# Moving the per-head normalisation of q and k from GpSimd to VectorE in a fused attention and FFN layer

## The edit

The four operations that normalise q, and the four that normalise k, go from GpSimd to VectorE: subtract the mean (f32, one value for each head, broadcast), multiply by the reciprocal deviation (the same form), multiply by gamma, add beta (both 128x1024 bf16). They stand at the same place of the program, now in VectorE's list. The waits of the statistics on GpSimd go, and the transposes of the normalised tiles wait on VectorE.

```diff
-        def seg_stats(t, half, bigap, vPE_mm, eps, pl_wait):
+        def seg_stats(t, half, bigap, vPE_mm, eps):
...
             W("vector", "sPE", vPE_mm)
-            W("vector", "sPL", pl_wait)
             vDV_cp = INC("vector", "sDV", lambda e, b=bigap: e.tensor_copy(
                 out=zzb.ap(), in_=b))
...
                 vPE_qtr = transpose_group(
                     lambda c, tm1=tm1: n_q.ap()[:, c * 128:(c + 1) * 128],
-                    NCH, [("sPL", vPL_qap[tm1])], "q")
+                    NCH, [("sDV", vDV_nq[tm1])], "q")
...
             if t < NT:
-                W("gpsimd", "sAC", vAC_rsq)
-                W("gpsimd", "sPE", vPE_qtr_d.get(t - 1, 0))
-                W("gpsimd", "sDV", vDV_reps)
+                W("vector", "sAC", vAC_rsq)
+                W("vector", "sPE", vPE_qtr_d.get(t - 1, 0))
...
-                OP("gpsimd", lambda e, mu_b=mu_b, zz3=zz3, nq3=nq3:
+                OP("vector", lambda e, mu_b=mu_b, zz3=zz3, nq3=nq3:
                    e.tensor_tensor(out=nq3, in0=zz3, in1=mu_b,
                                    op=ALU.subtract))
-                OP("gpsimd", lambda e, rs_b=rs_b, nq3=nq3:
+                OP("vector", lambda e, rs_b=rs_b, nq3=nq3:
                    e.tensor_tensor(out=nq3, in0=nq3, in1=rs_b, op=ALU.mult))
-                OP("gpsimd", lambda e: e.tensor_mul(
+                W("vector", "sDV", vDV_reps)
+                OP("vector", lambda e: e.tensor_mul(
                     n_q.ap(), n_q.ap(), reps["gq"].ap()))
-                vPL_qap[t] = INC("gpsimd", "sPL", lambda e: e.tensor_add(
+                vDV_nq[t] = INC("vector", "sDV", lambda e: e.tensor_add(
                     n_q.ap(), n_q.ap(), reps["bq"].ap()))
...
             if t < NT:
-                W("gpsimd", "sAC", vAC_rsk)
-                W("gpsimd", "sPE", vPE_ktr_d.get(t - 1, 0))
+                W("vector", "sAC", vAC_rsk)
+                W("vector", "sPE", vPE_ktr_d.get(t - 1, 0))
...
-                OP("gpsimd", lambda e: e.tensor_mul(
+                OP("vector", lambda e: e.tensor_mul(
                     n_k.ap(), n_k.ap(), reps["gk"].ap()))
-                vPL_kap[t] = INC("gpsimd", "sPL", lambda e: e.tensor_add(
+                vDV_nk[t] = INC("vector", "sDV", lambda e: e.tensor_add(
                     n_k.ap(), n_k.ap(), reps["bk"].ap()))
```

More of the change, by code:

```diff
@@ L309, in build_nc @@
         vS_xres, vPE_xtr_d, vAC_out_d, vPL_h1_d, sO_d = {}, {}, {}, {}, {}
-        vDV_h0_d, vAC_y0_d, vPL_qap, vPL_kap = {}, {}, {}, {}
+        vDV_h0_d, vAC_y0_d = {}, {}
         vPE_qtr_d, vPE_ktr_d, vDV_nq, vDV_nk = {}, {}, {}, {}
@@ L727, in build_nc @@
                 vPE_qkv_q[t] = qkv_wave(t, 0)
-                mu, rs, vAC_rsq, vDV_cpq = seg_stats(
-                    t, 0, big1.ap(), vPE_qkv_q[t], 1e-5,
-                    vPL_kap.get(t - 1, 0))
+                mu, rs, vAC_rsq, vDV_cpq = seg_stats(t, 0, big1.ap(),
+                                                     vPE_qkv_q[t], 1e-5)
                 G["big1"], G["big1k"] = vDV_cpq, "sDV"
@@ L765, in build_nc @@
                 vPE_qkv_k[t] = qkv_wave(t, 2)
-                mu2, rs2, vAC_rsk, vDV_cpk = seg_stats(
-                    t, 1, big1.ap(), vPE_qkv_k[t], 1e-5, vPL_qap.get(t, 0))
+                mu2, rs2, vAC_rsk, vDV_cpk = seg_stats(t, 1, big1.ap(),
+                                                       vPE_qkv_k[t], 1e-5)
                 G["big1"], G["big1k"] = vDV_cpk, "sDV"
@@ L772, in build_nc @@
                     lambda c: n_k.ap()[:, c * 128:(c + 1) * 128], NCH,
-                    [("sPL", vPL_kap[tm1])], "k")
+                    [("sDV", vDV_nk[tm1])], "k")
                 vPE_ktr_d[tm1] = vPE_ktr
@@ L796, in build_nc @@
                     [128, 16, 64])
-                OP("gpsimd", lambda e, mu2_b=mu2_b, zz3=zz3, nk3=nk3:
+                OP("vector", lambda e, mu2_b=mu2_b, zz3=zz3, nk3=nk3:
                    e.tensor_tensor(out=nk3, in0=zz3, in1=mu2_b,
                                    op=ALU.subtract))
-                OP("gpsimd", lambda e, rs2_b=rs2_b, nk3=nk3:
+                OP("vector", lambda e, rs2_b=rs2_b, nk3=nk3:
                    e.tensor_tensor(out=nk3, in0=nk3, in1=rs2_b, op=ALU.mult))
-                OP("gpsimd", lambda e: e.tensor_mul(
+                OP("vector", lambda e: e.tensor_mul(
                     n_k.ap(), n_k.ap(), reps["gk"].ap()))
-                vPL_kap[t] = INC("gpsimd", "sPL", lambda e: e.tensor_add(
+                vDV_nk[t] = INC("vector", "sDV", lambda e: e.tensor_add(
                     n_k.ap(), n_k.ap(), reps["bk"].ap()))
```

## The program it belongs to

```python
qkv = (x @ W_qkv + b_qkv).reshape(b, s, 3, H, D).transpose(2, 0, 3, 1, 4)  # H=16, D=64
q, k, v = (qkv[0], qkv[1], qkv[2])
q = _layernorm(q, q_gamma, q_beta)      # over the 64 features of a head
k = _layernorm(k, k_gamma, k_beta)
scores = jnp.einsum('bhqd,bhkd->bhqk', q, k) / math.sqrt(D)
masked = (col > row) | (row - col >= WINDOW)          # WINDOW=512
attn = jax.nn.softmax(jnp.where(masked, -jnp.inf, scores), axis=-1)
out = attn @ v -> (b, s, e) @ W_out + b_out
x = _layernorm(x + out)
x = _layernorm(x + ffn(x))   # RMS norm, int8 quantisation of x, @ w_int8.T * scale, bias
```

## The kernel as it stood

| | |
|---|---|
| Time, median of 3 runs (lowest to highest) | 1896.13 us (1895.28 to 1904.8) |
| The profiled execution: its time, its span on the slowest core | 1892.76 us, 1891.2 us |
| Spans of the 8 cores | 1878.1 to 1891.2 us |
| Busy: VectorE, TensorE matmul, GpSimd, ScalarE | 905.8 us (48%), 849.9 us (45%), 618.3 us (33%), 404.8 us (21%) |
| Mean granted TensorE clock | 0.659 |
| Chain that ended last, by engine | VectorE 38%, TensorE 25%, issue 11%, GpSimd 11%, ScalarE 7%, DMA 4% |

### One profiled run, no edit

How to read it: one execution, slowest core, us unless ns; L and a number is a source line. 1 busy time by engine, 2 the same in 40 slices (tenths; PEclk the granted TensorE clock), 3 DMA queues, 4 the chain that set the end, 5 groups by cost and what they waited for, 6 DMA issues and landing times.

```text
span 1891.2 us, 20920 instructions; the slowest of 8 cores (1878.1 to 1891.2 us)
## 1 busy us (share of the span) xinstructions
PE 849.9 (45%) x5096; PEld 427.6 (23%) x5096; DVE 905.8 (48%) x1873; ACT 404.8 (21%) x849; POOL 618.3 (33%) x409
## 2 busy tenths in 40 slices
PE   0143335526354454536444453635545453644621
PEld 0011112212122222213232322313222221332300
DVE  2121242463646546363645536364654636475455
ACT  0000021121222222122222212122222212332211
POOL 0003343333332614344351524344261424442200
PEclk9996666667666575756657575756657575656565
DMA  9420000000010000001010000101000000000000
GB/s 154 89 61 6 6 1 6 6 12 6 1 29 1 23 6 23 6 1 29 1 28 1 23 6 1 29 1 29 1 23 6 23 1 1 24 23 1 23 11 23
DMA packets 11807, 35.10 MB, mean 19 GB/s; under 512 B 1322, under 2 KB 1450, under 8 KB 11690
## 3 DMA queue, kind: packets, MB, share of 16 engines
q0 software_dynamic: 4480, 12.59, 4.3%
q1 hardware_dynamic: 7210, 21.17, 3.3%
HBM read 37.97 MB, written 8.39 MB: 25 GB/s over the span
## 4 chain that ended last, share of the span: by engine, by line
DVE 38%; PE 25%; issue 11%; POOL 11%; ACT 7%; DMA 4%; DVEq 2%; another core or an unknown queue 2%; ACTq 0%; POOLq 0%; SPq 0%
PE big L331 8%; PE big L823 5%; PE ptp L186 3%; PE big L853 3%; DVE probsT L196 3%; ACT probs L445 3%; POOL probs L451 2%; DMA rci<-w 2%; PE avp L477 2%; DVE zzb L350 2%; DVE lar L548 2%; POOL n_q L754 2%; DVE arena L360 2%; DVE fence L172 2%; DVE negC L438 2%
## 5 line engine op out<-in xcount | busy, mean ns | idle before, releaser
L451 POOL TENSOR_TENSOR probs<-probs,mask4s 128x640 bf16<-128x640 bf16 (+4 forms) x256 | 328.1, 1282 | 950.7 <-ACT probs L445 938.4
L186 PE MATMUL ptp<-idents,probs 128*128 128x128 bf16 x1120 | 160.2, 302 | 494.1 <-DVE probsT L196 224.1
L331 PE MATMUL big<-wqkvb,xfm 128*128 128x512 bf16 x768 | 226.0, 461 | 47.1 <-DVE vtm L714 29.6
L186 PEld LDWEIGHTS ptp<-idents,probs 128*128 128x128 bf16 x1120 | 100.2, 130 | 580.6 <-issue 580.1
L196 DVE COPY probsT<-ptp 128x640 bf16<-128x640 bf16 (+4 forms) x256 | 115.1, 450 | 75.5 <-PE ptp L186 53.7
L350 DVE CAST zzb<-big 128x1024 bf16<-128x1024 f32 x32 | 39.2, 1225 | 232.9 <-POOL n_q L760 141.9
L477 PE MATMUL avp<-vtm,probsT 128*128 128x65 bf16 x1120 | 106.7, 241 | 57.5 <-ACT araw L490 26.8
L357 ACT ACTIVATE sqqk<-zzb 128x1024 bf16<-128x1024 bf16 x32 | 33.8, 1057 | 450.6 <-DVE zzb L350 450.6
L445 ACT ACTIVATE probs<-scp,negC 128x640 bf16<-128x640 f32 (+4 forms) x128 | 93.1, 728 | 164.5 <-DVE fence L172 134.8
L823 PE MATMUL big<-woutb,afm 128*128 128x512 bf16 x256 | 91.3, 520 | 77.2 <-DVE afm L196 77.2
L331 PEld LDWEIGHTS big<-wqkvb,xfm 128*128 128x128 bf16 x768 | 85.5, 115 | 176.0 <-issue 126.4
(11 more groups left out here) (119 smaller groups left out, 1411.2 us busy)
## 6 DMA issues: line engine op xcount, KB each, us to landing
xres<-x SPq DMA_DIRECT2D x16, 512.0 KB, 4.5
out<-x1b SPq DMA_DIRECT2D x16, 512.0 KB, 2.9
wqkvb<-wqkv POOLq DMA_DIRECT2D x1, 6144.0 KB, 43.7
rci<-w SPq DMA_DIRECT2D x16, 256.0 KB, 2.8
xbf<-x POOLq DMA_DIRECT2D x16, 256.0 KB, 4.2
woutb<-wout POOLq DMA_DIRECT2D x1, 2048.0 KB, 55.6
mask4s<-mask SPq DMA_DIRECT2D x1, 160.0 KB
idents<-ident SPq DMA_DIRECT2D x1, 32.0 KB
```

The costliest lines, as they stand in the source:

```text
L186: fn = lambda e, src=src, c=c: e.transpose(ptb[:, c * 128:(c + 1) * 128], src, ident.ap())
L331: OP("tensor", lambda e, l=lhs, r=rhs, ps=ps, kk=kk: e.matmul(ps, l, r, start=(kk == 0), stop=False))
L451: e.tensor_mul(pb[:, 0:w], pb[:, 0:w], mask4.ap()[:, moff:moff + w]))
```

## Expected

The prediction put VectorE's idle wait for GpSimd's q normalisation on the path, and in early rounds the x load issued behind k. Gains of 54 us there and 23 in 13 steady rounds made 77; it forecast 1822 us, range 1798 to 1860.

## Timing with the edit

New time over old: 0.9647, so faster.

The kernel takes 1829.39 us (median of 9 runs, 1827.88 to 1842.41) against 1896.41 us for the kernel before (10 runs): a ratio of 0.9647, 95% interval 0.9628 to 0.9667. The profiled execution's span is 1826.1 us, 65.1 us less than before.

What follows compares the result with a forecast made beforehand.

Steps and rivals of the forecast that it cites:

- q: VectorE before overwriting zzb with k: 8.9 us idle for GpSimd becomes 4.2 of its own work, gaining some 4.7 a round.
- k: Between attention output and the copy the projection waits for: k, hidden before, costs 4.2 us a round, about 0.8 coming back.
- The early rounds: First three rounds: x load no longer issued after GpSimd's k normalisation, gaining 20, as much again, and about 14 us; 54 together.
- the estimate from the copy: VectorE's two all-bf16 normalisation operations: 692 ns, taken from its bf16 copy for lack of a tensor-tensor row.
- The 0.8: Attention output on VectorE (L521): falls from 2015 ns beside GpSimd's work to 1225, giving about 0.8 us back a round.
- The term that was off: Steady rounds: net gain of 1 to 2 us each, about 23 us over 13 rounds.
- The sum of 77 us: Whole kernel: 54 us from the first three rounds plus 23 from the 13 steady rounds.
- The way to the other side: All eight moved operations take 2.0 us: q gains about 0.5, k costs 8.4, 1956 us; slower by over 0.5%: chance 0.04.

## Afterwards

### Why the prediction was right

The change took the kernel from 1896.4 to 1829.4 us, where 1822 was forecast. Three things make up the gain. The main cause is q: VectorE stood idle for GpSimd's q normalisation for 141.9 us, and doing that work itself takes 4.2 us a round. With q alone moved the kernel took 1818.8 us, 76 less than the 1894.3 of the kernel before, run beside it. The second is the load of the next x tile, which no longer waits in GpSimd's list behind k: with the load issued earlier in the kernel before, and nothing moved to VectorE, it took 1858.5 us, 36 less. The third takes back what the second gives, and more: k's own work on VectorE. With k alone moved, which also frees the load, the kernel took 1899.2 us, no gain; and k taken back to GpSimd, with the load kept early, took 1779.1, 50 less than the change.

The gain lies mostly at the start, 51 of the 65 us by which the profiled span shrank being ahead of the v eviction of round 3. The load's gain falls there, and in the later rounds q's gain and k's cost nearly cancel. That is how the prediction had placed it.

**The early rounds.** The prediction said that the x load is issued only behind GpSimd's k normalisation, and that without it rounds 0 to 2 gain 20, 20 and 14 us, 54 in sum. The intervals between the v evictions fell from 51.3, 49.2 and 66.6 us to 29.4, 31.8 and 54.1: 21.9, 17.5 and 12.6, in sum 52. TensorE's wait for the load fell from 75.5 to 6.5 us. With q alone moved the load stayed behind k, and the v eviction of round 3 came 14 us earlier; with k alone moved it came 40 earlier. This step held. The step rested on the order of instructions in one engine's list, and on the row in which the load starts only after the last k operation.

**q.** The prediction said that VectorE's idle wait for GpSimd, 8.9 us a round, becomes 4.2 us of its own work. The work is 4.2 us as forecast: two operations with a broadcast f32 input at 1225 to 1277 ns, two all-bf16 ones at 692, and gaps. The trace before had no all-bf16 tensor-tensor operation on VectorE; the estimate from the copy held. The Trainium skill, in "VectorE: DVE Perf Modes", section "The perf-mode tier table (the rule you actually need)", gives `tensor_tensor` a doubled rate when its tensors are bf16 in SBUF and the single rate for f32; the trace agrees, with 692 ns for two bf16 inputs against 1225 where one is f32, for the same 1024 elements.

The gain in a steady round is 4.1 us, not 4.7 (49.2 to 45.1 from the q copy to the k copy). The mean wait of 8.9 contains early rounds with up to 10.2; a steady round waited 8.5.

**k.** The prediction said that k, hidden before, would stand between the attention output and the copy that the projection waits for, at 4.2 us less 0.8 a round. In a steady round it costs 3.6 us of the step from the k copy to the next v eviction (51.8 to 55.4), and TensorE's wait ahead of the projection rose by 43.0 us, from 77.2 to 120.2. With k alone on VectorE the part behind round 3's start grew by 48 us. The 0.8 is real: the attention output fell from 2015 to 1225 ns in the mean, and was back at 2006 with k on GpSimd and only q moved.

**The term that was off** is the sum over the later 13 rounds, put at "about 23" us. It measured 13.8. Its own terms, 4.7 for q and 3.4 for k, make 17 over 13 rounds, so 23 was more than they bear out. By steps, q gained 54.5 us between VectorE's q copy and k copy behind round 3's start, where 13 times 4.7 is 61, and k cost 44.7 behind the k copy, where 13 times 3.4 is 44: q was put too high and k was right. A further 4.0 us came from the step between the v eviction and the q copy, which the prediction did not consider: its matmuls ran at a granted clock of 1.00 (2.4 GHz) in 6 of these 13 rounds instead of 4. To that extent the time came out near the forecast by luck. The sum of 77 us would also have given 1819 us, not 1822. Measured were 67.0 us in the times and 65.1 in the profiled spans.

**The way to the other side** was that all eight operations take 2.0 us, as the attention output did before. None did: 1277 ns is the largest mean. That 2.0 us belonged to the overlap with GpSimd's k normalisation, and the change removed the overlap along with the work.

The part behind round 3's start also moved by a few us beyond the work that was moved. With the load issued earlier and nothing else changed it was 6.8 us longer: 4.6 of that lie between the q copy and the k copy, where GpSimd now issues the load before it normalises q, and 3.4 between the v eviction and the q copy, where the matmuls ran at a granted clock of 1.00 in only 2 of 13 rounds, against 4 before; the other steps give 1.2 back. With q alone moved this part gained 59.5 us where 13 rounds of 4.1 make 53: 54.7 lie between the q copy and the k copy, and 7.3 in the step of the matmuls, at 1.00 in 8 of 13 rounds. What stays open is why the clock is granted in one round and not in another.

### What to carry to other kernels

Before moving work off an engine, read what else stands in that engine's list behind the work: here a DMA issue, which was worth 36 us by its place alone and needed no move. Judge the parts of a change separately: q had a waiting engine on the other side, and moving it alone was worth 76 us; k was hidden, and its work on VectorE cost more than the load that it freed gave back (k alone moved: no gain). Only splitting them shows that a combination (q moved, k left, load early) takes 1779 us. The new place of an issue has its price too: the load ahead of q delayed q's start by about 1.0 us a round. A wait that is averaged over all rounds overstates what a steady round can give back.

### What the runs showed of the hardware

Contention between GpSimd and VectorE did not end with the move. The attention output was freed, but another VectorE operation with two f32 inputs, `hb` plus `x1b`, kept its 2.0 us, although the q normalisation that ran beside it had gone. Before and after:

```profile
L646 DVE TENSOR_TENSOR hb<-hb,x1b 128x1024 f32<-128x1024 f32 x16 | 32.4, 2024 | 1.7
```

```profile
L645 DVE TENSOR_TENSOR hb<-hb,x1b 128x1024 f32<-128x1024 f32 x16 | 32.4, 2023 | 1.7
```

After, in a steady round:

```profile
1201.65 1.23 DVE L643 TENSOR_TENSOR hb<-hb,fbrep 128x1024 f32<-128x1024 f32 x1
...
1202.16 1.97 POOL L450 TENSOR_TENSOR probs<-probs,mask4s 128x640 bf16<-128x640 bf16 x1 [5.00 <-ACT probs L444]
...
1202.98 2.23 DVE L645 TENSOR_TENSOR hb<-hb,x1b 128x1024 f32<-128x1024 f32 x1
...
1205.32 1.23 DVE L750 TENSOR_TENSOR n_q<-zzb,arena 128x1024 bf16<-128x1024 bf16 x1
```

GpSimd's mask multiplication still overlaps it by 1.15 us. The multiplication is stretched itself, 1.97 us against 1.40 elsewhere; it began while VectorE's addition before (`hb` plus `fbrep`) was still running. The Trainium skill, in "GPSIMD Engine Reference", section "Key points", says that GpSimd shares its SBUF interfaces with VectorE and that VectorE instructions with two SBUF inputs contend for them; the trace agrees, with the fastest `hb` addition at 1225 ns and the usual one at 2.2 us.

The addition took 2.23 us both with 1.15 us of overlap (after) and with 2.08 (before, in the rounds with the q normalisation as well). It lost its 1.0 us to the mask multiplication, which had begun first. The q normalisation began later and paid itself: its first operation took 2.70 us beside the addition and 1.90 in rounds without it. One attention output of the kernel before that began just ahead of a k operation took its 1.23 us, and the k operation took 3.15 us instead of 2.11:

```profile
279.93 1.23 DVE L521 TENSOR_TENSOR attn<-araw,rcp 128x1024 bf16<-128x1024 bf16 x1
279.99 3.15 POOL L802 TENSOR_TENSOR n_k<-n_k,gkrep 128x1024 bf16<-128x1024 bf16 x1
```

In each of these rows the instruction that began second took the delay.

The granted clock goes with how long TensorE's second projection wave (q's 16 matmuls) takes. Before, in a stretch of 7.7 us from the v eviction to the q copy, and after, in the same stretch of another round, now 6.0 us (stretch, us, then busy us and instructions of PE, PEld, DVE, ACT and POOL, granted clock, DMA share, GB/s):

```profile
1328.20:1335.90 7.70, 6.04 (x23) 2.30 (x24) 1.39 (x2) 0.00 (x0) 0.00 (x0) 0.78 0.00 0
```

```profile
1265.60:1271.60 6.00, 4.31 (x22) 1.84 (x23) 1.39 (x2) 0.00 (x0) 0.00 (x0) 1.00 0.00 0
```

The granted clock was 0.78 in the first, between the two levels of 1.2 and 2.4 GHz, and 1.00, the level of 2.4 GHz, in the second. The 16 matmuls took 5.30 us in the first and 3.61 in the second. The other rounds of both kernels agree: the 13 with a clock of 1.00 in this stretch took 5.96 to 6.03 us, and the 19 with 0.65 to 0.79 took 7.55 to 7.97. Of 16 rounds, 5 were short before the change and 8 after.
